# Two groups to a transfer between the phases of a graph network, and rings of eight in its node phases

## The chip, the cores and the metric

The kernel runs on one core of a Trainium2 chip. The metric is the device time of one execution in microseconds. The kernel before takes 10189.4 us, the median of three runs (10188.44 to 10206.15).

## What is computed

There are 50,000 nodes with 128 channels and 50,000 edges. Four graph layers follow one another, each added to its input and normalised over the channels: an equivariant message layer, a three-step GCN, a weighted sum over neighbours, and a GIN of three layers. GIN is the part that the change touches:

```python
h = x @ W_atom + b_atom;  ea = edge_attr @ W_bond + b_bond
for i in range(3):
    agg = segment_sum(relu(h[src] + ea), dst)
    z = ((1 + eps[i]) * h + agg) @ W1[i] + b1[i]      # 256 channels
    z = relu(batch_norm(z)) @ W2[i] + b2[i]           # 128 channels
    h = relu(batch_norm(z))
out = h @ W_out + b_out
```

A batch norm takes its mean and variance over all nodes, so each GIN layer is cut in two at each of them, and what lies between goes through HBM.

## The kernel before

All is float32. The nodes are padded to 50,176 and handled in G = 98 groups of 512 (W = 512 columns, P = 128 partitions, J = 4 tiles of 128 nodes). A group of 128 channels is a tile of 128 x 512, 256 KB, 2 KB a partition; GIN's 256 channels of a group are 512 KB, 4 KB a partition.

The program is a chain of phases with a barrier between them. Edge phases (`segment_sum`, `edge_sum`) gather rows with GpSimd's indirect DMAs and sum them by receiver; their loops have 14 groups in a round. Node phases go over the 98 groups. They are `norm_rows` (three times; a residual, a layer norm, in two of them a product as well), `gcn_rows` (twice), `gin_in` (layer 0) and `gin_next` (layers 1 and 2), which make the 256 channels and store them to `wide_cols`, `gin_middle` (three times), which loads them, applies the batch norm and relu, multiplies by the second matrix and stores `y_cols` (in layers 0 and 1 the rows `h` as well, for the next gathers), and `final_rows`, which loads `y_cols` and `x`, and makes the output. `gin_next` loads `y_cols` too.

Each engine runs its own program in a node phase. `paced(eng, *stages, ring)` writes it: one step for each group, in which each stage handles the group that lies its lead ahead (for loads) or behind (for stores). The steps of the middle are a hardware loop over `ring` steps at a time, with the steps before and after it written out. Step s of a phase on SyncE (SP), which issues all the loads and stores, is in `gin_middle`: the store of rows of group s-4 (layers 0 and 1), the store of y of group s-1, the load of the 256 channels of group s+3. A load into a slot of a ring waits until the group that had the slot has been used (`wait(sp, wide_down, 2 * (g - RING + 1))`), and every issue stands behind the waits ahead of it in SP's order.

All node phases share one constant, `RING = 4`: it is the number of slots of each of their tiles in SBUF and of their semaphores, and the number of steps in a round of `paced`. `norm_rows`, `gcn_rows` and their helpers `spread_sums` and `normalise` take it as well; their text does not change in the diff. In `spread_sums` the window of sums is loaded 6 groups ahead (`near`, L1651), shifted by GpSimd or ScalarE (`level`, L1661), transposed and multiplied by a one-hot matrix that VectorE makes (`select`, L1669). In `normalise` VectorE measures (L1731 to L1738), GpSimd raises to -0.5 (L1725), VectorE makes the shift (L1746), ScalarE applies both (L1753).

In `gin_middle` ScalarE's relu is L2170, TensorE's products L2200, VectorE's statistics L1957 and copy of y L2190; SP's issues are L2146 (load), L2150 (y) and L2154 (rows). In `final_rows` they are L2240 (y), L2242 (x), L2249 (output), with ScalarE's relu in L2261 and VectorE's sum in L2290. `y_cols` has the memory of `messages`, a scratch array that nothing else uses.

Of the kernel before, what the change touches and what calls it, by code (L numbers as in the profile page):

```python
# [24 lines left out]
P = 128  # L25
N = 50000
J = 4
G = (N + P * J - 1) // (P * J)
T = G * J
NP = T * P  # L30
W = J * P
# [1 line left out]
REST = N - FULL * T  # L33
LASTP = (N - (G - 1) * W) // J
PAD = NP - 1
RING = 4
SPAN = 7
BODY = 2 * SPAN
SPANS = G // SPAN
# [27 lines left out]
def x_rows(t, last=False):  # L67

    if last:
        return t[(G - 1) * W:N, :].rearrange("(p j) d -> p (j d)", j=J)  # L70
    return t[0:(G - 1) * W, :].rearrange("(g p j) d -> g p (j d)", p=P, j=J)


def loop(eng, body):
# [1885 lines left out]
def gin_in(nc, k, m, layer, h_rows, sums, wide_cols, stats):  # L1960

    with nc.cleanup_on_exit(), ExitStack() as ctx:
# [1 line left out]
        sb, ps, sem = ph.sb, ph.ps, ph.sem  # L1964
        h_in, u_t = (sb(n, [P, RING, W]) for n in ("h_in", "u_t"))
        u, wide_sb = sb("u", [P, 2, W]), sb("wide_sb", [P, RING, 2, W])
        came, stored = ([sem(f"{n}{r}") for r in range(RING)] for n in ("came", "stored"))
        u_made, u_turned, u_down, wide, wide_down, counted, passed_sp = (sem(n) for n in (
            "u_made", "u_turned", "u_down", "wide", "wide_down", "counted", "passed_sp"))
        spread_ps, spreads, window_in, level_in, choose_in, turn_in, down_in, spread_in = spread_sums(nc, k, ph, "r", sums, u_made, 1, banks=1)  # L1970
# [9 lines left out]
        @block.sync  # L1980
        def _(sp):
            def front(i, g, slot):
                wait(sp, u_made, g - RING + 1, passed_sp)
                sp.dma_start(h_in[:, slot, :], rows_of(h_rows, g)).then_inc(came[slot], 16)

            def back(i, g, slot):
                wait(sp, wide_down, 2 * g + 2, passed_sp)
                sp.dma_start(block_of(wide_cols, g), wide_sb[:, slot, :, :].rearrange("p h f -> p (h f)")).then_inc(stored[slot], 16)
            paced(sp, (back, -2), window_in(sp), (front, 4), ring=RING)
            for slot in range(RING):  # L1990
                sp.wait_ge(stored[slot], 16 * ((G + RING - 1 - slot) // RING))

        @block.vector
        def _(v):
# [15 lines left out]
        @block.scalar  # L2010
        def _(act):
            def turn_down(i, g, slot):
                wait(act, u_turned, g + 1)
                wait(act, wide, 2 * (g - RING + 1))
                nc.scalar.copy(u_t[:, slot, :], u_ps[:, :]).then_inc(u_down, 1)

            def wide_out(i, g, slot):
                wait(act, stored[slot], 16 * i)
# [24 lines left out]
def gin_next(nc, k, m, layer, affine, y_cols, sums, wide_cols, stats):  # L2043
# [3 lines left out]
    with nc.cleanup_on_exit(), ExitStack() as ctx:  # L2047
# [4 lines left out]
        came, stored = ([sem(f"{n}{r}") for r in range(RING)] for n in ("came", "stored"))  # L2052
# [11 lines left out]
        @block.sync  # L2064
        def _(sp):
            def front(i, g, slot):
                wait(sp, h_made, g - RING + 1, passed_sp)
                sp.dma_start(y_in[:, slot, :], block_of(y_cols, g)).then_inc(came[slot], 16)

            def back(i, g, slot):  # L2070
                wait(sp, wide_down, 2 * g + 2, passed_sp)
                sp.dma_start(block_of(wide_cols, g), wide_sb[:, slot, :, :].rearrange("p h f -> p (h f)")).then_inc(stored[slot], 16)
            paced(sp, (back, -2), window_in(sp), (front, 5), ring=RING)
            for slot in range(RING):
                sp.wait_ge(stored[slot], 16 * ((G + RING - 1 - slot) // RING))

        @block.scalar
        def _(act):
            def hidden(i, g, slot):
                wait(act, came[slot], 16 * (i + 1))  # L2080
                wait(act, u_made, g - 1)
                nc.scalar.activation(h_t[:, slot % 2, :], y_in[:, slot, :], ACT.Relu, bias=affine[:, 0, 1:2],
                                     scale=affine[:, 0, 0:1]).then_inc(h_made, 1)

            def wide_out(i, g, slot):
                wait(act, stored[slot], 16 * i)
# [34 lines left out]
def gin_middle(nc, k, m, layer, wide_cols, stats, y_cols, stats2, y_rows=None):  # L2121

    with nc.cleanup_on_exit(), ExitStack() as ctx:
# [7 lines left out]
        came, stored, rows_stored = ([sem(f"{n}{r}") for r in range(RING)] for n in ("came", "stored", "rows_stored"))  # L2131
# [10 lines left out]
        @block.sync  # L2142
        def _(sp):
            def front(i, g, slot):
                wait(sp, wide_down, 2 * (g - RING + 1), passed_sp)
                sp.dma_start(wide_in[:, slot, :, :].rearrange("p h f -> p (h f)"), block_of(wide_cols, g)).then_inc(came[slot], 16)  # L2146

            def back(i, g, slot):
                wait(sp, y_down, g + 1, passed_sp)
                sp.dma_start(block_of(y_cols, g), y_t[:, slot, :]).then_inc(stored[slot], 16)  # L2150

            def rows_out(i, g, slot):
                wait(sp, rows_down, g + 1, passed_sp)
                sp.dma_start(rows_of(y_rows, g), y_sb[:, slot, :]).then_inc(rows_stored[slot], 16)  # L2154
            paced(sp, *([(rows_out, -4)] if y_rows is not None else []), (back, -1), (front, 3), ring=RING)
            for slot in range(RING):
                sp.wait_ge(stored[slot], 16 * ((G + RING - 1 - slot) // RING))
                if y_rows is not None:
                    sp.wait_ge(rows_stored[slot], 16 * ((G + RING - 1 - slot) // RING))

        @block.scalar
        def _(act):
            act.wait_ge(affine_in, 1)

            def hidden(i, g, slot):
                par = slot % 2
                wait(act, came[slot], 16 * (i + 1))
# [12 lines left out]
        def _(v):  # L2180
            v_part(v)

            def part(i, g, slot):
                par = slot % 2
                wait(v, product, g + 1)
                group_stats(nc, stats2, 0, g, y_ps[par][:, :], isinstance(g, int) and g == G - 1).then_inc(counted, 1)
                wait(v, stored[slot], 16 * i)
# [24 lines left out]
def final_rows(nc, k, m, y_cols, stats2, x, out):  # L2212

    layer = LAYERS - 1
    with nc.cleanup_on_exit(), ExitStack() as ctx:
# [6 lines left out]
        came = [sem(f"came{r}") for r in range(RING)]  # L2222
# [13 lines left out]
        @block.sync  # L2236
        def _(sp):
            def front(i, g, slot):
                wait(sp, normed, g - 3, passed_sp)
                sp.dma_start(y_t[:, slot, :], block_of(y_cols, g)).then_inc(came[slot], 16)  # L2240
                wait(sp, summed, g - 3, passed_sp)
                sp.dma_start(x_in[:, slot, :], rows_of(x, g)).then_inc(x_came[slot], 16)  # L2242

            def back(i, g, slot):
# [10 lines left out]
        def _(act):  # L2255
            act.wait_ge(affine_in, 1)

            def norm(i, g, slot):
                wait(act, came[slot], 16 * (i + 1))
# [43 lines left out]
def program(nc, w, out):  # L2303
# [5 lines left out]
         "sum_r": scratch("sum_r", [P, NP]), "sum_s": scratch("sum_s", [P, NP])}  # L2309
    groups = [scratch(f"groups{n}", [G, P, W]) for n in range(2)]  # L2310
    messages, bonds = groups
    wide_cols = scratch("wide_cols", [G, P, 2 * W])
    y_cols = messages
    s1, sa, sb, x2, x3, own, h = (scratch(n, [NP, P]) for n in ("s1", "sa", "sb", "x2", "x3", "own", "h"))
    with ExitStack() as ctx:
        k = fixed_tiles(nc, ctx)
# [50 lines left out]
```

## Time and profile before

| what | value |
|---|---|
| median of three runs | 10189.4 us (10188.44 to 10206.15) |
| the profiled execution | 10198.95 us, its span 10197.3 us |
| mean granted TensorE clock | 0.898 |
| bytes moved, mean rate | 1889.39 MB, 185 GB/s |
| TensorE matmul, weight load | 77%, 55% of the span |
| VectorE, ScalarE, GpSimd | 66%, 51%, 53% of the span |

The span runs from the first to the last instruction, and the execution's own time is 1.65 us more. The profiled execution lies 9.55 us above the median. The twelve node phases take 3622 us of the span together. A DMA share is the mean busy share of the core's 16 DMA engines. Idle time of an engine is listed with what ended it; "issue" means that nothing the profile shows was waited for.

### The profile page before, as it was taken

Reading aid. Unit: us, or ns where it says so; the run is one execution under the profiler, and the core shown is the slowest. Engines: PE = TensorE matmul, PEld = TensorE weight load, DVE = VectorE, ACT = ScalarE, POOL = GpSimd, SP = SyncE. Lnnn points to the kernel's source line nnn. Section 1 sums busy time; section 2 is a strip of 40 time slices with the busy share of each in tenths; the row PEclk is TensorE's granted clock in tenths of the full one; section 3 lists DMA queues with packets and bytes.
Section 4 is the critical chain, followed back from the end, with each engine's and each line's share of the span. In section 5 each row is a group of like instructions: output and inputs, shape, how many; then the busy total and the mean of one; then the engine's idle time right before and its main releaser. Section 6 shows DMA issues by size and latency. Waiting matters only on the chain. (4 is left out here: it accounts for less than half of the span.)

```text
span 10197.3 us, 211610 instructions
## 1 busy us (share of the span) xinstructions
PE 7840.7 (77%) x43682; PEld 5615.9 (55%) x43683; DVE 6694.0 (66%) x20512; ACT 5159.8 (51%) x12754; POOL 5436.5 (53%) x7086
## 2 busy tenths in 40 slices
PE   5899966679957877876788879657985588656968
PEld 1344435556546756755567778556634564455626
DVE  7999962266586565567788658556744585456848
ACT  0266644434464465465467559424562266423758
POOL 0277757746467715715766756674307741375403
PEclk9999987889988999999999889778997799877996
DMA  0000015622266787788887339546894589746988
GB/s 6 1 3 3 3 28 185 200 59 84 86 228 192 207 279 225 207 262 262 256 259 246 103 105 305 181 150 223 287 358 136 152 304 334 242 150 198 322 283 297
DMA packets 966464, 1889.39 MB, mean 185 GB/s; under 512 B 178651, under 2 KB 181856, under 8 KB 965852
## 3 DMA queue, kind: packets, MB, share of 16 engines
q1 hardware_dynamic: 828124, 1650.72, 47.7%
q0 software_dynamic: 137984, 234.70, 9.6%
q8 instruction: 128, 2.10, 0.1%
q14 instruction: 228, 1.87, 0.1%
HBM read 1059.55 MB, written 825.20 MB: 185 GB/s over the span
## 5 line engine op out<-in xcount | busy, mean ns | idle before, releaser
L773 POOL DMA_INDIRECT rows<-h,idx x1568 | 1548.5, 988 | 503.3 <-issue 466.0
L877 DVE TENSOR_TENSOR acc<-acc,part 128x128 f32 (+1 forms) x2744 | 843.2, 307 | 1357.5 <-issue 569.6
L1661 POOL COPY level<-near 128x128 f32 x2352 | 733.3, 353 | 730.1 <-PE z L1680 530.0
L1700 PE MATMUL spread<-z,select 128*128 128x128 f32 x4704 | 689.9, 293 | 294.3 <-issue 166.2
L936 PE MATMUL in<-ident,rows 128*128 128x128 f32 x1176 | 265.6, 366 | 736.1 <-DMA rows<-h,idx 736.1
L1700 PEld LDWEIGHTS spread<-z,select 128*128 128x128 f32 x4704 | 610.2, 203 | 368.4 <-issue 224.7
L2200 PE MATMUL y<-wide_sb,w_gin 128*128 128x512 f32 x1176 | 586.7, 626 | 192.5 <-ACT wide_sb L2170 184.7
L489 PE MATMUL look<-table,lo_t 128*128 128x392 f32 x1568 | 698.5, 527 | 6.8
L265 POOL DMA_INDIRECT sorted_r<-out_rows,idx x392 | 377.2, 962 | 584.9 <-DVE idx L391 426.9
L1688 ACT COPY z<-z 128x512 f32<-128x512 f32 x784 | 455.3, 581 | 457.5 <-PE z L1680 452.1
L1725 POOL TENSOR_TENSOR inverse<-spread,minus_half 128x4 f32<-128x4 f32 x392 | 465.8, 1188 | 378.1 <-DVE spread L1738 378.1
L936 PEld LDWEIGHTS in<-ident,rows 128*128 128x128 f32 x1176 | 170.1, 181 | 805.8 <-issue 534.9
L2170 ACT ACTIVATE wide_sb<-wide_in,affine 128x512 f32<-128x512 f32 x588 | 446.1, 806 | 320.2 <-DMA wide_in<-wide_cols 245.6
L773 POOL DMA_INDIRECT rows<-sb,idx x392 | 384.5, 981 | 397.7 <-ACT idx L787 282.2
L923 PE MATMUL part<-equal,rows 128*128 128x128 f32 x2352 | 350.9, 295 | 316.4 <-issue 113.0
L773 POOL DMA_INDIRECT rows<-sa,idx x392 | 379.6, 968 | 382.3 <-ACT idx L787 270.5
L317 DVE TENSOR_SCALAR one_hi<-cols,hi 128x392 f16<-128x392 f16 x1568 | 578.7, 587 | 0.0
L1680 PE MATMUL z<-ident,level 128*128 128x128 f32 x3136 | 499.1, 284 | 92.8 <-POOL level L1661 74.0
L415 ACT COPY table<-run 128x392 f32<-128x392 f32 x782 | 379.4, 485 | 368.0 <-PE run L492 368.0
L1278 POOL DMA_INDIRECT rows<-h,idx x392 | 399.2, 1018 | 245.3 <-ACT idx L1286 140.8
L1669 DVE TENSOR_TENSOR select<-cols,place_r 128x512 f32<-128x512 f16 x686 | 487.4, 711 | 42.5 <-PEq L1233 26.6
L1753 ACT ACTIVATE o<-y,shift,inverse 128x128 f32<-128x128 f32 x1176 | 483.5, 482 | 48.8 <-DVE shift L1746 46.8
(365 smaller groups left out, 22299.4 us busy)
## 6 DMA issues: line engine op xcount, KB each, us to landing
near<-sum_r SPq DMA_DIRECT2D x686, 256.0 KB
wide_cols<-wide_sb SPq DMA_DIRECT2D x294, 512.0 KB
wide_in<-wide_cols SPq DMA_DIRECT2D x294, 512.0 KB
sum_r<-sum_sb SPq DMA_DIRECT2D x392, 256.0 KB, 2.2
own<-self_q SPq DMA_DIRECT2D x294, 256.0 KB
plus<-groups SPq DMA_DIRECT2D x294, 256.0 KB, 2.8
sum_r<-acc SPq DMA_DIRECT2D x294, 256.0 KB
groups<-y_t SPq DMA_DIRECT2D x294, 256.0 KB
```

Source lines behind the costliest of these rows:

```text
L317: nc.vector.tensor_scalar(one_hi[:, c, slot, :], k["cols16"][:, :], hi[c][:, ds(t)], None, ALU.is_equal).then_inc(done, 1)
L489: nc.tensor.matmul(look_ps[c][:, 0:T], lo_t[:, c, r, :], table[:, c, :], start=True, stop=False)
L773: nc.gpsimd.indirect_dma_start(rows[:, ring, j, :], None, table, bass.IndirectOffsetOnAxis(ap=idx[:, ring, j:j + 1], axis=0)).then_inc(cam ...
L877: nc.vector.tensor_tensor(to, to, of, ALU.add).then_inc(gathered, 1)
L1661: last = copy(level[:, slot % 2, j, :], near[:, slot, ds(spots[j], P)])
L1669: nc.vector.tensor_tensor(select[:, slot % 2, :, :], k["cols16"][:, 0:P].unsqueeze(1).to_broadcast([P, J, P]), k["place_" + c][:, ds(g * J ...
L1680: t = nc.tensor.transpose(z_ps[slot % banks][:, j * P:(j + 1) * P], level[:, slot % 2, j, :], k["ident"][:, :])
L1688: nc.scalar.copy(z[:, slot % 2, :, :].rearrange("p j d -> p (j d)"), z_ps[slot % banks][:, :]).then_inc(z_down, 1)
L1700: t = nc.tensor.matmul(spread_ps[par][:, j * P:(j + 1) * P], of[:, par, j, :], by[:, par, j, :], start=True, stop=True)
L1725: nc.gpsimd.tensor_tensor(inverse[:, slot, :], spread[:, slot, :], minus_half[:, :], ALU.pow).then_inc(raised, 1)
L1753: last = nc.scalar.activation(to[:, slot, j * P:(j + 1) * P], y[:, slot, j * P:(j + 1) * P], ACT.Identity, bias=shift[:, slot, j:j + 1], s ...
L2200: t = nc.tensor.matmul(y_ps[par][:, :], m["gin2"][:, layer, h, :], wide_sb[:, par, h, :], start=h == 0, stop=h == 1)
```

## The change

`RING` becomes 8 for all node phases, so the loop of every engine there has eight steps in a round. `wide_cols` and `y_cols` are laid out in pairs of groups, [49, 128, 2048] and [49, 128, 1024], and are stored and loaded a pair at a time: 1 MB with 8 KB a partition, and 512 KB with 4 KB. An even step issues the load of a pair of y (an odd one that of a pair of 256 channels, as its lead is 5), and a store goes out once the odd group of the pair is made. The leads of these loads go from 3 to 5 in `gin_middle` and from 5 to 6 in `gin_next`; that of `final_rows` stays 4. `final_rows` waited for group g-4 before it loaded group g, and now for g-8 or g-7. `y_cols` has memory of its own. What the engines compute is the same.

```diff
-RING = 4
+RING = 8
+PAIRS = RING // 2
+def pair_of(t, i, slot):
+    q = PAIRS * i + slot // 2
+    return t[q] if isinstance(q, int) else t[bass.DynSlice(q, 1)].rearrange("a p f -> (a p) f")
+def pairs_in(r):
+    return (G // 2 + PAIRS - 1 - r) // PAIRS
...
 # gin_in and gin_next, the store
             def back(i, g, slot):
-                wait(sp, wide_down, 2 * g + 2, passed_sp)
-                sp.dma_start(block_of(wide_cols, g), wide_sb[:, slot, :, :].rearrange("p h f -> p (h f)")).then_inc(stored[slot], 16)
+                if slot % 2:
+                    wait(sp, wide_down, 2 * g + 2, passed_sp)
+                    sp.dma_start(pair_of(wide_cols, i, slot), wide_sb[:, slot - 1:slot + 1, :, :].rearrange("p a h f -> p (a h f)")).then_inc(stored[slot // 2], 16)
...
 # gin_next, the load
-                wait(sp, h_made, g - RING + 1, passed_sp)
-                sp.dma_start(y_in[:, slot, :], block_of(y_cols, g)).then_inc(came[slot], 16)
+                if slot % 2 == 0:
+                    wait(sp, h_made, g - RING + 2, passed_sp)
+                    sp.dma_start(y_in[:, slot:slot + 2, :].rearrange("p a f -> p (a f)"), pair_of(y_cols, i, slot)).then_inc(came[slot // 2], 16)
-            paced(sp, (back, -2), window_in(sp), (front, 5), ring=RING)
+            paced(sp, (back, -2), window_in(sp), (front, 6), ring=RING)
...
 # gin_middle
             def front(i, g, slot):
-                wait(sp, wide_down, 2 * (g - RING + 1), passed_sp)
-                sp.dma_start(wide_in[:, slot, :, :].rearrange("p h f -> p (h f)"), block_of(wide_cols, g)).then_inc(came[slot], 16)
+                if slot % 2 == 0:
+                    wait(sp, wide_down, 2 * (g - RING + 2), passed_sp)
+                    sp.dma_start(wide_in[:, slot:slot + 2, :, :].rearrange("p a h f -> p (a h f)"), pair_of(wide_cols, i, slot)).then_inc(came[slot // 2], 16)
             def back(i, g, slot):
-                wait(sp, y_down, g + 1, passed_sp)
-                sp.dma_start(block_of(y_cols, g), y_t[:, slot, :]).then_inc(stored[slot], 16)
+                if slot % 2:
+                    wait(sp, y_down, g + 1, passed_sp)
+                    sp.dma_start(pair_of(y_cols, i, slot), y_t[:, slot - 1:slot + 1, :].rearrange("p a f -> p (a f)")).then_inc(stored[slot // 2], 16)
-            paced(sp, *([(rows_out, -4)] if y_rows is not None else []), (back, -1), (front, 3), ring=RING)
+            paced(sp, *([(rows_out, -4)] if y_rows is not None else []), (back, -1), (front, 5), ring=RING)
...
 # final_rows
             def front(i, g, slot):
-                wait(sp, normed, g - 3, passed_sp)
-                sp.dma_start(y_t[:, slot, :], block_of(y_cols, g)).then_inc(came[slot], 16)
-                wait(sp, summed, g - 3, passed_sp)
+                if slot % 2 == 0:
+                    wait(sp, normed, g - RING + 2, passed_sp)
+                    sp.dma_start(y_t[:, slot:slot + 2, :].rearrange("p a f -> p (a f)"), pair_of(y_cols, i, slot)).then_inc(came[slot // 2], 16)
+                wait(sp, summed, g - RING + 1, passed_sp)
                 sp.dma_start(x_in[:, slot, :], rows_of(x, g)).then_inc(x_came[slot], 16)
...
-    wide_cols = scratch("wide_cols", [G, P, 2 * W])
-    y_cols = messages
+    wide_cols = scratch("wide_cols", [G // 2, P, 4 * W])
+    y_cols = scratch("y_cols", [G // 2, P, 2 * W])
```

## Rows read from the trace of the kernel before

**Rows 1.** The page: a queue that brings code; packets, MB, share of 16 engines.
```profile
q14 instruction: 228, 1.87, 0.1%
```

**Rows 2.** Stretches of the twelve node phases in order; columns: stretch, length, PE, PEld, DVE, ACT, POOL busy (instructions), granted clock, DMA share, GB/s.
```profile
2790.00:3134.00 344.00, 195.20 (x1176) 167.46 (x1176) 290.96 (x1274) 209.62 (x490) 225.18 (x491) 0.82 0.68 224
3657.00:3894.00 237.00, 155.48 (x1176) 134.52 (x1176) 169.09 (x490) 190.65 (x588) 0.00 (x0) 0.98 0.95 326
4420.00:4671.00 251.00, 164.83 (x1176) 142.72 (x1176) 168.70 (x490) 190.42 (x588) 0.00 (x0) 0.93 0.92 307
5205.00:5560.00 355.00, 335.02 (x2450) 276.68 (x2450) 313.96 (x1470) 302.31 (x686) 224.92 (x490) 0.97 0.87 290
6105.00:6447.00 342.00, 324.86 (x2450) 278.28 (x2450) 278.86 (x1176) 303.74 (x686) 215.41 (x490) 0.97 0.90 301
6993.00:7347.00 354.00, 345.34 (x1960) 245.51 (x1960) 264.53 (x392) 210.93 (x392) 141.92 (x392) 0.98 0.87 290
7348.00:7641.00 293.00, 238.90 (x784) 116.25 (x784) 132.69 (x204) 194.83 (x294) 0.82 (x2) 0.98 0.97 350
8189.00:8500.00 311.00, 302.86 (x1568) 207.81 (x1568) 263.49 (x392) 223.17 (x392) 142.23 (x392) 0.98 0.95 330
8502.00:8794.00 292.00, 239.16 (x784) 116.41 (x784) 132.63 (x204) 194.84 (x294) 0.74 (x2) 0.97 0.97 351
9347.00:9657.00 310.00, 302.72 (x1568) 207.71 (x1568) 262.78 (x391) 223.02 (x392) 142.14 (x392) 0.98 0.95 331
9659.00:9935.00 276.00, 193.80 (x392) 68.33 (x392) 132.68 (x204) 148.62 (x196) 0.83 (x2) 0.97 0.84 279
9936.00:10193.00 257.00, 207.67 (x882) 154.23 (x882) 219.29 (x1085) 226.54 (x488) 99.36 (x101) 0.68 0.90 298
```

**Rows 3.** DMA queues from 1492 to 1496 us, small packets; packets, MB, share.
```profile
q1 hardware_dynamic: 976, 0.02, 12.1%
```

**Rows 4.** The waits: layer 0's middle (7390 to 7620), layer 2's (9700 to 9920).
```profile
ACT wide_sb L2170 <- DMA wide_in<-wide_cols: 59.3, 74, 1.9
...
ACT wide_sb L2170 <- DMA wide_in<-wide_cols: 83.6, 74, 3.0
```

**Rows 5.** Timeline of layer 2's middle; start, length, engine, what.
```profile
9799.75 0.34 SPq L2146 DMA_DIRECT2D wide_in<-wide_cols  x1
...
9803.12 0.68 DVE L2190 COPY y_t<-y 128x512 f32<-128x512 f32 x1
...
9804.72 0.34 SPq L2146 DMA_DIRECT2D wide_in<-wide_cols  x1
9804.89 1.52 ACT L2170 ACTIVATE wide_sb<-wide_in,affine 128x512 f32<-128x512 f32 x2 [1.74 <-DMA wide_in<-wide_cols]
```

**Rows 6.** The waits of the first `norm_rows`, 2850 to 3100 us.
```profile
DVE y L1867 <- issue: 10.0, 19, 0.5
```

**Rows 7.** The chain within `final_rows`, 9960 to 10180 us, longest pieces.
```profile
9968.32 4.44 DMA y_t<-groups
9976.16 4.38 DMA y_t<-groups
```

**Rows 8.** Timeline of VectorE in `final_rows`, three sums in a row.
```profile
9980.17 0.69 DVE L2290 TENSOR_TENSOR y<-out,x_in 128x512 f32<-128x512 f32 x1
...
9983.19 0.69 DVE L2290 TENSOR_TENSOR y<-out,x_in 128x512 f32<-128x512 f32 x1
...
9985.62 0.69 DVE L2290 TENSOR_TENSOR y<-out,x_in 128x512 f32<-128x512 f32 x1
```

**Rows 9.** A stretch of `segment_sum`, columns as in rows 2.
```profile
3360.00:3540.00 180.00, 149.73 (x1066) 124.90 (x1066) 99.72 (x254) 82.08 (x250) 136.71 (x143) 1.00 0.72 208
```

**Rows 10.** DMA queues in the stretch of rows 9; packets, MB, share.
```profile
DMA packets 20033, 37.52 MB, mean 208 GB/s; under 512 B 4000, under 2 KB 4000, under 8 KB 20033
...
q1 hardware_dynamic: 15480, 28.17, 50.7%
q0 software_dynamic: 4553, 9.35, 21.3%
```

More of the change, by code:

```diff
@@ L1966, in gin_in @@
         u, wide_sb = sb("u", [P, 2, W]), sb("wide_sb", [P, RING, 2, W])
-        came, stored = ([sem(f"{n}{r}") for r in range(RING)] for n in ("came", "stored"))
+        came, stored = ([sem(f"{n}{r}") for r in range(count)] for n, count in (("came", RING), ("stored", PAIRS)))
         u_made, u_turned, u_down, wide, wide_down, counted, passed_sp = (sem(n) for n in (
@@ L1986, in back @@
             def back(i, g, slot):
-                wait(sp, wide_down, 2 * g + 2, passed_sp)
-                sp.dma_start(block_of(wide_cols, g), wide_sb[:, slot, :, :].rearrange("p h f -> p (h f)")).then_inc(stored[slot], 16)
+                if slot % 2:
+                    wait(sp, wide_down, 2 * g + 2, passed_sp)
+                    sp.dma_start(pair_of(wide_cols, i, slot), wide_sb[:, slot - 1:slot + 1, :, :].rearrange("p a h f -> p (a h f)")).then_inc(stored[slot // 2], 16)
             paced(sp, (back, -2), window_in(sp), (front, 4), ring=RING)
-            for slot in range(RING):
-                sp.wait_ge(stored[slot], 16 * ((G + RING - 1 - slot) // RING))
+            for r in range(PAIRS):
+                sp.wait_ge(stored[r], 16 * pairs_in(r))
         @block.vector
@@ L2017, in wide_out @@
             def wide_out(i, g, slot):
-                wait(act, stored[slot], 16 * i)
+                wait(act, stored[slot // 2], 16 * i)
                 wait(act, counted, 2 * (g - RING + 1))
@@ L2051, in gin_next @@
         h_t, wide_sb = sb("h_t", [P, 2, W]), sb("wide_sb", [P, RING, 2, W])
-        came, stored = ([sem(f"{n}{r}") for r in range(RING)] for n in ("came", "stored"))
+        came, stored = ([sem(f"{n}{r}") for r in range(PAIRS)] for n in ("came", "stored"))
         h_made, u_made, wide, wide_down, counted, passed_sp = (sem(n) for n in ("h_made", "u_made", "wide", "wide_down", "counted", "passed_sp"))
@@ L2066, in front @@
             def front(i, g, slot):
-                wait(sp, h_made, g - RING + 1, passed_sp)
-                sp.dma_start(y_in[:, slot, :], block_of(y_cols, g)).then_inc(came[slot], 16)
+                if slot % 2 == 0:
+                    wait(sp, h_made, g - RING + 2, passed_sp)
+                    sp.dma_start(y_in[:, slot:slot + 2, :].rearrange("p a f -> p (a f)"), pair_of(y_cols, i, slot)).then_inc(came[slot // 2], 16)
             def back(i, g, slot):
-                wait(sp, wide_down, 2 * g + 2, passed_sp)
-                sp.dma_start(block_of(wide_cols, g), wide_sb[:, slot, :, :].rearrange("p h f -> p (h f)")).then_inc(stored[slot], 16)
-            paced(sp, (back, -2), window_in(sp), (front, 5), ring=RING)
-            for slot in range(RING):
-                sp.wait_ge(stored[slot], 16 * ((G + RING - 1 - slot) // RING))
+                if slot % 2:
+                    wait(sp, wide_down, 2 * g + 2, passed_sp)
+                    sp.dma_start(pair_of(wide_cols, i, slot), wide_sb[:, slot - 1:slot + 1, :, :].rearrange("p a h f -> p (a h f)")).then_inc(stored[slot // 2], 16)
+            paced(sp, (back, -2), window_in(sp), (front, 6), ring=RING)
+            for r in range(PAIRS):
+                sp.wait_ge(stored[r], 16 * pairs_in(r))
         @block.scalar
@@ L2079, in hidden @@
             def hidden(i, g, slot):
-                wait(act, came[slot], 16 * (i + 1))
+                wait(act, came[slot // 2], 16 * (i + 1))
                 wait(act, u_made, g - 1)
@@ L2085, in wide_out @@
             def wide_out(i, g, slot):
-                wait(act, stored[slot], 16 * i)
+                wait(act, stored[slot // 2], 16 * i)
                 wait(act, counted, 2 * (g - RING + 1))
@@ L2130, in gin_middle @@
         back_ps = [ps("back0", [P, 512]), ps("back1", [P, 512])] if y_rows is not None else None
-        came, stored, rows_stored = ([sem(f"{n}{r}") for r in range(RING)] for n in ("came", "stored", "rows_stored"))
+        came, stored, rows_stored = ([sem(f"{n}{r}") for r in range(count)] for n, count in (("came", PAIRS), ("stored", PAIRS), ("rows_stored", RING)))
         wide_down, product, y_down, counted, backed, rows_down, passed_sp = (sem(n) for n in (
@@ L2144, in front @@
             def front(i, g, slot):
-                wait(sp, wide_down, 2 * (g - RING + 1), passed_sp)
-                sp.dma_start(wide_in[:, slot, :, :].rearrange("p h f -> p (h f)"), block_of(wide_cols, g)).then_inc(came[slot], 16)
+                if slot % 2 == 0:
+                    wait(sp, wide_down, 2 * (g - RING + 2), passed_sp)
+                    sp.dma_start(wide_in[:, slot:slot + 2, :, :].rearrange("p a h f -> p (a h f)"), pair_of(wide_cols, i, slot)).then_inc(came[slot // 2], 16)
             def back(i, g, slot):
-                wait(sp, y_down, g + 1, passed_sp)
-                sp.dma_start(block_of(y_cols, g), y_t[:, slot, :]).then_inc(stored[slot], 16)
+                if slot % 2:
+                    wait(sp, y_down, g + 1, passed_sp)
+                    sp.dma_start(pair_of(y_cols, i, slot), y_t[:, slot - 1:slot + 1, :].rearrange("p a f -> p (a f)")).then_inc(stored[slot // 2], 16)
             def rows_out(i, g, slot):
@@ L2154, in rows_out @@
                 sp.dma_start(rows_of(y_rows, g), y_sb[:, slot, :]).then_inc(rows_stored[slot], 16)
-            paced(sp, *([(rows_out, -4)] if y_rows is not None else []), (back, -1), (front, 3), ring=RING)
-            for slot in range(RING):
-                sp.wait_ge(stored[slot], 16 * ((G + RING - 1 - slot) // RING))
-                if y_rows is not None:
+            paced(sp, *([(rows_out, -4)] if y_rows is not None else []), (back, -1), (front, 5), ring=RING)
+            for r in range(PAIRS):
+                sp.wait_ge(stored[r], 16 * pairs_in(r))
+            if y_rows is not None:
+                for slot in range(RING):
                     sp.wait_ge(rows_stored[slot], 16 * ((G + RING - 1 - slot) // RING))
@@ L2166, in hidden @@
                 par = slot % 2
-                wait(act, came[slot], 16 * (i + 1))
+                wait(act, came[slot // 2], 16 * (i + 1))
                 wait(act, product, g - 1)
@@ L2186, in part @@
                 group_stats(nc, stats2, 0, g, y_ps[par][:, :], isinstance(g, int) and g == G - 1).then_inc(counted, 1)
-                wait(v, stored[slot], 16 * i)
+                wait(v, stored[slot // 2], 16 * i)
                 if y_rows is not None:
@@ L2221, in final_rows @@
         out_ps = [ps("out0", [P, 512]), ps("out1", [P, 512])]
-        came = [sem(f"came{r}") for r in range(RING)]
+        came = [sem(f"came{r}") for r in range(PAIRS)]
         x_came = [sem(f"x_came{r}") for r in range(RING)]
@@ L2258, in norm @@
             def norm(i, g, slot):
-                wait(act, came[slot], 16 * (i + 1))
+                wait(act, came[slot // 2], 16 * (i + 1))
                 wait(act, product, g - 1)
```

## The prediction

> **What bounds the kernel now.** I first cut the span into its phases and read the twelve node phases, because everything that the change touches is there: they take 3622 us, and the other 6576 us keep their instructions [rows 2]. I read three columns of each row against its length.
>
> In six phases compute fills the phase, or nearly. In `gin_in` and both `gin_next` TensorE is busy 345 of 354, 303 of 311 and 303 of 310 us. In the second and third `norm_rows` it is 335 of 355 and 325 of 342. In the first `norm_rows` VectorE leads with 291 of 344 us at a DMA share of 0.68 [rows 2]. In both `gcn_rows` the DMA share is 0.95 and 0.92 and no engine comes near. In the middles of layers 0 and 1 the DMA engines are busy 0.97 of the time, at 350 GB/s. The middle of layer 2, which stores no rows, has 0.84 at 279 GB/s, and TensorE, VectorE and ScalarE are all under 200 of 276 us: nothing is full there.
>
> Then I read the waits of the middles. ScalarE stands 59 of 230 us for `wide_in` in layer 0, and 84 of 220 us in layer 2 [rows 4]. The timeline of layer 2 tells why. A load goes out at 9799.75, the relu that it frees starts at 9804.89, so 5.1 us later; the relu takes 1.5. A copy of y ends at 9803.80 and the next load goes out at 9804.72, 0.9 later, for the store stands between them in SP's order [rows 5]. With the product and the statistics between relu and copy, estimated at 3.3 us from the phase's busy times a group (193.8/98 for TensorE, 132.7/98 for VectorE, copy included), the loop is 5.1 + 1.5 + 3.3 + 0.9 = 10.8 us. Four slots share it: 2.7 us a group. The phase gives 276/98 = 2.8. So the ring of four and the latency of a load set this phase, not bandwidth.
>
> **What larger rows save.** A packet is one row of one partition. Small ones show what a packet costs without its bytes: 976 packets with 0.02 MB in 4 us of 16 engines at 12.1% are 7.9 ns each [rows 3]. A middle loads 98 x 128 = 12,544 rows of 4 KB and stores 12,544 of 2 KB; both halve, and of the 16 completion packets of each of 196 transfers half go. That is 12,544 + 1,568 = 14,112 packets fewer, x 7.9 / 16 = 7.0 us of all engines. `gin_next` saves the same, `gin_in` and `final_rows` half. Where an engine fills the phase (`gin_in`, `gin_next`) this is hidden under TensorE, and is counted at nothing; if that cover were gone, it would be worth at most 3.5 + 7 + 7.
>
> **The middles.** Layer 0 and 1: the DMA engines are busy 0.97 x 293 = 284 us. 7.0 off that, and with eight slots 2 us of the 9 idle ones: **-9 us each**, -18. From below the saving is 7.0 minus the longer last store (256 KB more, 0.7 us at 350 GB/s), so -6; from above all idle time goes too, -16.
>
> The Trainium skill ("DMA: Bandwidth & Descriptors", Specifications) gives a core about 358 GB/s of HBM. These phases' 350 and 351 GB/s lie at it. If bytes were the limit, the 98 MiB of a phase would take 287 us and the saving would be 6 each instead of 9; no row here holds the engines at more for long.
>
> Layer 2: the DMA engines are busy 0.84 x 276 = 232 us, 225 without the packets. The new ring has four pairs. A pair's load is issued when the pair four before it is done, so eight groups share one latency. A 1 MB load takes 512 KB longer, 1.5 us at 350 GB/s; 5.1 + 1.5, two relus of 1.5, and 3.3 + 1.4 + 0.9 behind them make 15.2 us for eight groups, 1.9 each. TensorE's 193.8/98 = 2.0 a group is as low. The DMA engines' 225/98 = 2.3 becomes the limit, and at the share of 0.97 that the other middles reach, the phase takes 225/0.97 = 232 us: **-44 us**. Above: at 350 GB/s its 77 MB take 220 us, -56. Below: the packets alone, -7.
>
> **The loop edges.** `RING` also doubles the rounds of every node phase. In the first `norm_rows` VectorE stands 19 times for 10.0 us with nothing to wait for before `y`, once a round: 0.53 us [rows 6]. In `final_rows` three sums start at 9980.17, 9983.19 and 9985.62 [rows 8]: 3.02 over the edge, 2.43 inside, 0.59 for an edge. VectorE's loop in the first `norm_rows` covers 84 groups in 21 rounds, and afterwards 72 groups in 9. The 12 rounds saved are worth 12 x 0.53 = 6.4, and 12 groups more are written out without register work: **-7**. In the second and third `norm_rows` TensorE covers most of an edge: I take half, -3 and -4. In `gcn_rows`, at a DMA share of 0.95 and 0.92, SP's edge hardly counts: -2 each, although deeper rings also free the loads from `mix`. Together **-18 us**; nothing from below, since every edge can be covered elsewhere, and 5 phases x 7 = -35 from above. Other waits on a slot's reuse are three or more groups old already in these phases, so eight slots give nothing there.
>
> **Ends of phases.** In `gin_in` and `gin_next` the last store is now 1 MB and leaves after the last group: 512 KB more, 1.5 us at 350 GB/s, three times, **+4.5 us**. First loads of pairs are under the batch norm's preparation or under the first windows.
>
> **final_rows.** Here both signs occur. 12 edges of 0.59 would be -7. But the chain through the phase is the load of y: 4.44 us from 9968.32, and the next link starts 7.84 us later, three groups on [rows 7]. That is 2.61 a group, and 257/98 = 2.62 is the phase. Its lead stays at 4 behind the store of group s-3, and on even steps it is now twice as large: 256 KB more, 0.7 us. Three groups then take 8.5 and the fourth, ruled by VectorE, 2.4: 10.9 for four, 2.73 a group, +10 us. Edge and late load partly share one wait. I take **0**, with -8 and +12 as its ends. What is late next would be the relu L2261, and with it TensorE and VectorE's sum.
>
> **Sum.** -18 (middles 0 and 1) - 44 (middle 2) - 18 (edges) + 4.5 + 0 = -75.5 us. The profiled execution, 10198.95 us, would become 10123.4. It lies 9.55 above the median of the runs, so the forecast is **10114 us**, 0.74% faster. A measurement of this kernel tells about 0.2%, 20 us, from no change.
>
> **Rivals.**
> - *The rings work and the loads overlap*, as summed: 10114 us. 0.56.
> - *Larger loads are only later loads.* If a 1 MB load holds up its first group as much as eight slots give back, middle 2 keeps its 2.8 us a group and saves the packets, as the others do: -7 x 3 - 18 + 4.5 = -34.5, 10155 us. For it speaks that latency rises with load (5.1 us in a phase with share 0.84); against it that three pairs stay in flight behind the one in use. 0.16.
> - *Everything at its upper end*: -32 - 56 - 35 + 4.5 = -118, 10071 us. For it: no engine is full in layer 2. 0.14.
> - *No change to speak of*: middle 2 as in the second rival, edges covered, `final_rows` at +12: -21 + 4.5 + 12 = -4.5, 10185 us. 0.07.
> - *Slower: the doubled rounds no longer fit where an engine keeps its code.* Then each jump back fetches. Twelve phases of 9 rounds are 108 jumps. The queue of code has 228 packets at 0.1% of 16 engines, 0.7 us each [rows 1]; with a latency of 5.1 - 1.5 = 3.6 us as the middle's load has beyond its bytes a jump would cost 4.3 us, 464 in all: 10189.4 - 75.5 + 464 = 10578 us. It decides from 75.5/108 = 0.7 us a jump. Against it: `segment_sum` has 1066 products in 180 us. The whole phase, 3134 to 3657, takes 523 us for 98 groups, so the stretch holds 34 groups or so, 31 products each, 440 in a round of 14. The largest new round has 2450/98 x 8 = 200 [rows 2, 9]. And in that stretch the two data queues hold all 20,033 packets, 15,480 + 4,553, none brings code [rows 10]. 0.07 with whatever else could slow it, such as a worse place of `y_cols` in HBM.
>
> The Trainium skill ("Runtime: NRT & Kernel Launch", Instruction fetch mechanics) says that a taken branch to a target outside the window of pages held makes the engine fetch before it goes on. By that rule the slower rival is real once a round outgrows the window; the trace agrees only that a round of about 440 products does not.
>
> **Range and chances.** Eight in ten: 10070 to 10165 us. It takes in the first three cases and leaves the last two out. Faster by over 0.2%: 0.86. Within: 0.07. Slower by over 0.2%: 0.07.
>
> **What will show it.** In the profile after, the middle of layer 2 should be near 232 us at a DMA share of 0.97 and over 325 GB/s, with ScalarE's wait for `wide_in` no longer four-slot idle but that of full DMA engines. The middles of layers 0 and 1 should be near 284 us with 14,112 packets fewer each. `gin_in` and `gin_next` should stay within 2 us. The first `norm_rows` should lose 7 us, with about 9 waits on "issue" before `y` where there were 19 or so. In `final_rows` the pair's load should take some 0.7 us longer and stand in the chain every fourth group. Packets on the queues of code in the middle of a node phase would show the slower rival. The prediction is wrong if middle 2 stays above 260 us, or if a phase that I count at nothing moves by more than 5 us.

## The result and the profile after

The changed kernel takes 10041.2 us (median of 4 runs, 10035.1 to 10047.2) against 10194.5 for the one before on the same chip. The ratio is 0.9848, interval 0.9831 to 0.9865: 1.5% faster. The sign was right, the size was not: the forecast was 10114 with a range down to 10070. The profiled execution's span fell from 10197.3 to 10033.4 us.

The stretches of the changed kernel that answer to [rows 2], columns as there: the first `norm_rows`, the middles of layers 0, 1 and 2, and `final_rows`.

```profile
2796.00:3135.00 339.00, 197.12 (x1176) 169.19 (x1176) 290.97 (x1274) 209.31 (x490) 225.04 (x491) 0.81 0.68 228
7319.00:7577.00 258.00, 224.41 (x784) 114.58 (x784) 132.59 (x204) 190.92 (x294) 0.72 (x1) 0.97 0.99 399
8437.00:8697.00 260.00, 225.45 (x784) 114.78 (x784) 132.67 (x204) 190.70 (x294) 0.83 (x2) 0.97 0.98 396
9560.00:9771.00 211.00, 182.79 (x392) 70.63 (x392) 132.68 (x204) 146.82 (x196) 0.83 (x2) 0.97 0.93 365
9772.00:10029.00 257.00, 213.53 (x882) 157.28 (x882) 217.04 (x1085) 222.08 (x488) 99.26 (x100) 0.65 0.85 298
```

The DMA share of the middles of layers 0 and 1 hardly moved (0.97 to 0.99, 0.97 to 0.98), but the bandwidth behind it rose from 350 to 399 GB/s and from 351 to 396. That pair of columns is the heart of the case: the same "busy" moved 14% and 13% more bytes a microsecond.

Below, phases are measured from barrier to barrier, by the instruction that clears the semaphores in each trace. Before and after, in us:

```
phase                 before   after  difference  forecast
norm_rows 1            345.0   339.0     -6.0        -7
gcn_rows 1, 2    238.5,253.1  240.4,241.0  +1.9,-12.1  -2,-2
norm_rows 2, 3   356.8,343.5  351.9,333.9  -4.9,-9.6   -3,-4
gin_in                 355.7   356.4     +0.7       +1.5
gin_next 1, 2    313.2,313.1  314.4,314.5  +1.2,+1.5   +1.5,+1.5
gin_middle 0           294.5   259.0    -35.5        -9
gin_middle 1           294.3   260.5    -33.8        -9
gin_middle 2           277.4   211.1    -66.3       -44
final_rows             260.7   261.9     +1.2         0
the other phases, together                -2.1         0
```

The three middles give 135.6 of the 164 us between the two profiles, where 62 were forecast. Phases whose code is the same differ between two profiles too: kernels that share a middle agree within 3.3 us in it, the first `norm_rows` differs by up to 7, the third by 5.5 and a `gcn_rows` by 16. A smaller difference between two profiles shows nothing by itself.

What a DMA engine spends on a megabyte tells more than its share. These are the rows of the data queue in a steady stretch of each middle: layer 0 before (7390 to 7620 us) and layer 2 before (9700 to 9920); packets, MB, share of 16 engines.

```profile
q1 hardware_dynamic: 34699, 84.26, 101.7%
...
q1 hardware_dynamic: 23247, 63.50, 87.5%
```

And after: layer 0 (7360 to 7550), with the line of all packets above it, and layer 2 (9600 to 9750).

```profile
DMA packets 21872, 79.69 MB, mean 419 GB/s; under 512 B 2429, under 2 KB 2429, under 8 KB 17004
...
q1 hardware_dynamic: 21869, 79.66, 102.6%
...
q1 hardware_dynamic: 10683, 58.34, 99.5%
```

Share x 16 x length / MB is the engine time of a megabyte. Before it is 1.017 x 16 x 230 / 84.26 = 44.4 us in layer 0 and 48.5 in layer 2. After it is 39.2 and 40.9. Of layer 0's 5.2 us the packets saved explain little: before there are 412 of them to a megabyte, after 275, and 137 x 7.9 ns is 1.1 us. The rest, 4.1 us a megabyte, is time in which an engine was booked as busy without being needed for the bytes; what it was is the question of the runs below. The 21,872 packets less the 17,004 under 8 KB are 4868, and 38 loads of 128 rows are 4864: a row of 8 KB is one packet.

In layer 2 the waits of ScalarE for `wide_in` [rows 4] shrank from 83.6 in 220 us to 30.5 in 150 us. TensorE (the first busy time of the second line) isn't full yet, with 137 of 150.

```profile
ACT wide_sb L2188 <- DMA wide_in<-wide_cols: 30.5, 31, 2.1
...
9600.00:9750.00 150.00, 137.26 (x299) 53.45 (x299) 95.70 (x149) 111.09 (x149) 0.00 (x0) 1.00 1.00 389
```

### The profile page after: what moved, and what is told of

The parts are those of the page before. It is cut to its first block and busy times, and to the rows that moved or that the text cites. A ratio compares the mean times of both kernels' runs of the same rounds, so it can differ in the third digit from the quotient of the medians.

```text
span 10033.4 us, 205058 instructions
## 1 busy us (share of the span) xinstructions
PE 7813.3 (78%) x43682; PEld 5623.0 (56%) x43683; DVE 6684.3 (67%) x20512; ACT 5142.9 (51%) x12754; POOL 5436.9 (54%) x7086
## 2 busy tenths in 40 slices
DMA packets 881892, 1890.32 MB, mean 188 GB/s; under 512 B 169243, under 2 KB 172448, under 8 KB 843548
## 5 line engine op out<-in xcount | busy, mean ns | idle before, releaser
L2218 PE MATMUL y<-wide_sb,w_gin 128*128 128x512 f32 x1176 | 564.0, 610 | 97.6 <-ACT wide_sb L2188 96.6
L328 DVE TENSOR_SCALAR one_lo<-cols,lo 128x128 f16<-128x128 f16 x1568 | 502.7, 489 | 0.0
```

Source lines behind the costliest of these rows:

```text
L328: nc.vector.tensor_scalar(one_lo[:, c, slot, :], k["cols16"][:, 0:P], lo[c][:, ds(t)], None, ALU.is_equal)
L2218: t = nc.tensor.matmul(y_ps[par][:, :], m["gin2"][:, layer, h, :], wide_sb[:, par, h, :], start=h == 0, stop=h == 1)
```

## The experiments

Three theories stood at first. **D, depth**: with too few loads on their way an engine waits inside a load's packets, so what helps is to issue loads earlier. **R, row size**: rows of 8 KB are read without stalls. **M, memory**: `y_cols` no longer lies where it did. e5, e6, e8 and e9 are single executions, so of them only the phases of the profile are used.

**e1: rings of eight alone.** Single groups, rows of 4 and 2 KB, y in its old memory.

```diff
-RING = 4
+RING = 8
-            paced(sp, (back, -2), window_in(sp), (front, 5), ring=RING)      # gin_next
+            paced(sp, (back, -2), window_in(sp), (front, 6), ring=RING)
-  ... (back, -1), (front, 3), ring=RING)                                   # gin_middle
+  ... (back, -1), (front, 5), ring=RING)
-                wait(sp, normed, g - 3, passed_sp)                           # final_rows
+                wait(sp, normed, g - RING + 1, passed_sp)
-                wait(sp, summed, g - 3, passed_sp)
+                wait(sp, summed, g - RING + 1, passed_sp)
```

> Rings and rounds of eight in every node phase, the leads of the changed kernel, but one group to a transfer, rows of 4 and 2 KB, and y in its old memory. Theory D (depth: packets of loads are long only while too few loads stand in the queues): the middles come to within 8 us each of the changed kernel's 258, 260 and 211 us, mean time of all a little above its 10041, about 10065. Theory R (row size: a row of 8 KB is read in one go without the stalls that two of 4 KB had): the middles of layers 0 and 1 stay at 285 to 293 us, layer 2's falls to about 232 by its ring, in all about 10110. Theory M (memory: it was the place of y beside the 256 channels): as R.

Measured: 10040.3 us, ratio 0.9835 (0.9818 to 0.9851), the same as the whole change within the interval. In the total, then, merging two groups to a transfer is worth nothing that can be measured. The middles took 265.1, 265.4 and 203.6 us. The rows of layer 0 (7360 to 7560) and layer 2 (9600 to 9760):

```profile
q1 hardware_dynamic: 33963, 82.42, 104.0%
...
9600.00:9760.00 160.00, 158.89 (x335) 56.46 (x334) 107.00 (x166) 126.29 (x167) 0.00 (x0) 1.00 1.03 408
```

That is 40.4 us a megabyte with small rows, and in layer 2 TensorE is busy 158.89 of 160 us: the phase has a new limit, which the pairs don't let it reach. Theory D holds; R and M explain at most the 6 and 5 us by which the changed kernel's first two middles are shorter.

**e2: pairs alone.** The changed kernel with rings of four.

```diff
-RING = 8
+RING = 4
-            paced(sp, (back, -2), window_in(sp), (front, 6), ring=RING)      # gin_next
+            paced(sp, (back, -2), window_in(sp), (front, 4), ring=RING)
-  ... (back, -1), (front, 5), ring=RING)                                   # gin_middle
+  ... (back, -1), (front, 3), ring=RING)
```

> Pairs to a transfer in the layout of the changed kernel with y in its own memory, but rings and rounds of four, leads 3 and 4. Theory D: the middles don't gain, or lose, since only two pairs fit in the ring: layer 0's 290 us or more, layer 2's 280 or more, in all 10190 or more. Theory R: the middles of layers 0 and 1 fall to 262 us or so, even in short rings, in all 10130 or less.

Measured: 10244.8 us, ratio 1.0040 (1.0028 to 1.0053), slower than before. The middles of layers 0 and 1 took 313.1 and 311.7 us. Layer 2's fell to 258.6, which neither theory had; `final_rows` rose to 270.0. The two signs can be read from the issues in the trace. With two pairs in the ring a load goes out 0.4 us after the relu that frees its slots; before, 4.4 us lay between them, for product, copy and store stood there. But from the issue of the load to the first relu that it frees it is now 6.7 us in layer 2 where it was 4.9, and 8.6 in layers 0 and 1 where it was 5.5 (means of the steady part). In layer 2 a steady group takes 2.54 us where it took 2.72; in layer 0, with the stores of rows beside it, 3.10 where it took 2.86. So theory D came true in layers 0 and 1 and in the total, and its "280 or more" for layer 2 didn't.

**e3: y_cols in its own memory.**

```diff
-    y_cols = messages
+    y_cols = scratch("y_cols", [G, P, W])
```

> The kernel before with y_cols in memory of its own, nothing else. Theory M: the middles fall by 25 us each, 10120 in all. Theories D and R: within 0.2% of the kernel before, middles within 2 us.

Measured: ratio 0.9992 (0.9983 to 1.0002), the middles 293.6, 292.3 and 275.3 us, 0.9 to 2.1 less than before, within what the same code varies by. M falls.

**e4: rounds of eight alone.** The rings stay at four slots.

```diff
+    turns = 2 if ring == RING else 1
+    size = ring * turns
-    begin = -((low - ring) // ring) * ring
-    end = (G - 1 - high) // ring * ring
+    begin = -((low - size) // size) * size
+    end = (G - 1 - high) // size * size
...
-            g = ring * i + q + lead
+            g = size * i + q + lead
-                part(i + (q + lead) // ring, g, (q + lead) % ring)
+                part(turns * i + (q + lead) // ring, g, (q + lead) % ring)
```

> The kernel before with its rings of four, but the hardware loops of all node phases written out eight steps to a round. If the edges of rounds are what the norm and GCN phases gain by: first norm_rows -6 us, second -4, third -8, final_rows -6, the middles within 3 us, in all about 10165. If it is the eight slots: those phases stay within 1 us and all is within 0.1% of before.

Measured: 10176.3 us, ratio 0.9968 (0.9957 to 0.9980). The `norm_rows` lost 8.3, 4.6 and 3.5 us, the middles moved by 1.2 at most, `final_rows` lost 1.8. So in the first two `norm_rows` the gain is the edges', as much as the whole change gives (6.0, 4.9); in the third the change gives 9.6, e1 5.0, and e3, which changes nothing there, 5.5, so no gain is shown in it. The 8 us expected there and the 6 of `final_rows` did not come. In the changed kernel's first `norm_rows` (2850 to 3100) the waits of [rows 6] are 8 where there were 19, and 6.2 us less:

```profile
DVE y L1879 <- issue: 3.8, 8, 0.5
```

The price of one is what it was, 0.5 us. With rounds of sixteen (e11, below) 3 waits and 1.4 us are left of them.

**e5, e6, e7, e9: the lead of the middle's load.** All are e1 with another lead and nothing else: 3, 4, 7 and 2.

```diff
-  ... (back, -1), (front, 5), ring=RING)                                   # gin_middle
+  ... (back, -1), (front, 3), ring=RING)                                   # e5; 4 in e6, 7 in e7, 2 in e9
```

> The kernel with rings of eight and single groups, but the load of gin_middle only 3 groups ahead, as before the change. Theory D1 (what counts is how many loads are on their way, by the step in SP's order at which they go out): the middles are back at 294, 294 and 277 us, though there are eight slots. Theory D2 (eight slots count, since they take away the waits on their reuse): they stay at 265, 265 and 204.

> The same, 4 groups ahead. Theory D1, by the loop of a load's latency and the work behind it shared by lead + 1 groups (10.8 us by 5 in layer 2, 11.45 by 5 in layers 0 and 1): layer 2's middle 98 x 2.16 + 8 = 220 us, those of layers 0 and 1 no longer set by the loop and near 265 to 272. Theory D2: 265, 265 and 204.

> The same, 7 groups ahead, the most that eight slots allow. With 5 groups ahead TensorE was busy 159 of 160 us in the middle of layer 2 and the DMA engines full in those of layers 0 and 1, so by theory D1 nothing is left to gain: the middles within 2 us of 265, 265 and 204, in all 10040. If loads in flight still shorten the packets, layers 0 and 1 fall to 260.

> Rings of eight, single groups, the load of gin_middle only 2 groups ahead. Theory W (an engine that waits with a load begun is booked as busy, so long packets and a high DMA share come from too few loads on their way): three groups share the loop, 10.8/3 = 3.6 us a group in layer 2, 361 us, and 370 or so in layers 0 and 1; the bandwidth falls below 290 GB/s, and yet a 4 KB packet of the loads takes more than the 188 to 201 ns of lead 3. Theory C (packets get long by the rate, as reads and writes contend in HBM): the phases slow down as much, but at the lower rate packets shorten towards 159 ns.

The middles in us, and the engine time of a megabyte as above (from rows like those below):

```
lead (slots)       middle 0   middle 1   middle 2   us a MB, layer 0 / layer 2
2 (8)  e9            377.1      371.8      358.0       50.1 / 48.8
3 (4)  before        294.5      294.3      277.4       44.4 / 48.5
3 (8)  e5            295.4      295.9      276.5       44.2 / 47.8
4 (8)  e6            266.1      266.8      232.2       40.5 / 44.4
5 (8)  e1            265.1      265.4      203.6       40.4 / 40.5
7 (8)  e7            262.9      263.1      199.5       40.4 / 40.0
```

Three things are to be read. Eight slots with the old lead (e5) give nothing at all, so it is the place of the issue in SP's order that counts, and slots only make room for it. The loop of [rows 5] holds: 10.8 us shared by lead + 1 groups gave 361 us for lead 2 and 220 for lead 4, against 358 and 232 measured. The steady groups show it better than the phases. From one group's relu to the next, layer 2 takes 3.63, 2.71 and 2.21 us with leads 2, 3 and 4; times 3, 4 and 5 that is 10.9, 10.8 and 11.1. Of the 12 us missed for lead 4, 7 are the start and end of the phase, which take 15 us where 8 were assumed. With lead 5 a group takes 1.92 us and TensorE is full. And the engines' time of a megabyte rises as the rate falls, in layer 0 from 44 us at 364 GB/s to 50 at 281. Contention (theory C) would have it fall. These are the rows of e9 (7370 to 7670) and e5 (7350 to 7570) in layer 0:

```profile
7370.00:7670.00 300.00, 206.29 (x648) 100.06 (x648) 104.08 (x162) 160.39 (x243) 0.00 (x0) 0.95 0.88 281
...
q1 hardware_dynamic: 34753, 84.28, 88.0%
```

```profile
7350.00:7570.00 220.00, 185.63 (x616) 90.34 (x615) 98.73 (x154) 152.78 (x231) 0.00 (x0) 1.00 1.00 364
...
q1 hardware_dynamic: 32970, 80.01, 100.4%
```

With lead 2 the engines of the first row stand at a share of 0.88 for 281 GB/s; e1 gets 412 for 1.04. By packets: a 4 KB row of a load takes 188 to 192 ns in the mean in the first two middles with lead 3, 231 to 237 with lead 2, and 162 to 164 with lead 4 or more, while the 2 KB rows of the stores there keep 84 or 85 ns with every lead. The packets in the trace say more than their mean: with every lead the median 4 KB packet takes 159 ns, and only a tail is longer. In the steady stretches of layer 0 packets over 200 ns are 20% with lead 2 (559 ns in the mean), 8% with lead 3, and under 1% from lead 4 on. In the stretch of e9 above, their excess over 159 ns adds up to 50 us of each engine's 300, and (50.1 - 40.4) us a megabyte times 84.28 MB over 16 engines is 51: the tail is all of the difference. Theory W stands, in that a DMA share counts as busy the waiting within a few load packets; what they wait for is not shown. Only layer 2 at lead 2 is not longer by much than at lead 3 (206 against 201 ns); its share falls instead, from 0.87 to 0.67.

e7's total is 10026.0 us, ratio 0.9826 (0.9810 to 0.9843); its middles are 2, 2 and 4 us shorter than with lead 5, a little more than expected. In layer 2 TensorE is busy all the time (9600 to 9750 us):

```profile
9600.00:9750.00 150.00, 149.99 (x322) 54.35 (x321) 103.53 (x162) 121.69 (x161) 0.00 (x0) 1.00 1.04 414
...
ACT wide_sb L2170 <- DMA wide_in<-wide_cols: 22.9, 61, 0.5
```

ScalarE's waits for `wide_in` are left but hold up nothing.

**e8: `final_rows` with the load 6 ahead.**

```diff
-            paced(sp, (back, -3), (front, 4), ring=RING)
+            paced(sp, (back, -3), (front, 6), ring=RING)
```

> The changed kernel, with final_rows loading 6 groups ahead instead of 4. If the pair of y that comes late is what eats the gain by the edges there (my prediction): 262 falls to 254 us or so, VectorE's 217 to 219 us of work plus 35 of start and end. If the pair has nothing to do with it: 262 stays.

Measured: 253.7 us where the changed kernel has 261.9 (its total, a single execution, was 10048.3). The late pair is only part of that: with single groups and lead 4 the phase takes 257.2 to 258.3 us in the five kernels that have it (e1, e5, e6, e7, e9), and with single groups and lead 6 253.0 (e10). So the pair costs some 3.8 us at lead 4, and the other 4 or 5 are the two groups more of lead. In the changed kernel's chain (9810 to 9900 us) the load of y takes longer than in [rows 7]:

```profile
9839.57 5.63 DMA y_t<-y_cols
9859.73 5.77 DMA y_t<-y_cols
```

That is 1.2 to 1.4 us more than 4.4, twice what I gave it, but the links are 20 us apart and not 7.8. With e8 no wait for a load of y is left in ScalarE's list, and in the 253 us VectorE is busy 217 and ScalarE 229:

```profile
9792.00:10045.00 253.00, 203.69 (x882) 150.79 (x882) 216.87 (x1085) 228.97 (x490) 99.36 (x101) 0.68 0.89 305
```

**e10 and e11: the parts put together.** e10 keeps pairs in layers 0 and 1, has single groups and lead 7 in layer 2, and single groups 6 ahead in `final_rows`; e11 adds rounds of sixteen steps by the edit of e4.

```diff
-                gin_next(nc, k, m, layer, m["affine"], y_cols, d["sum_r"], wide_cols, stats)
-            gin_middle(nc, k, m, layer, wide_cols, stats, y_cols, stats2, h if layer < LAYERS - 1 else None)
-        final_rows(nc, k, m, y_cols, stats2, x3, out)
+                (gin_next if layer < LAYERS - 1 else gin_next_single)(
+                    nc, k, m, layer, m["affine"], y_cols, d["sum_r"], wide_cols if layer < LAYERS - 1 else wide_last, stats)
+            if layer < LAYERS - 1:
+                gin_middle(nc, k, m, layer, wide_cols, stats, y_cols, stats2, h)
+            else:
+                gin_middle_single(nc, k, m, layer, wide_last, stats, y_last, stats2)
+        final_rows(nc, k, m, y_last, stats2, x3, out)
```

> The best parts together: rings of eight; pairs where the DMA engines set the phase (layers 0 and 1, lead 5), single groups in layer 2, whose middle TensorE sets (lead 7), and final_rows on single groups 6 ahead. By the phases measured: 259 and 260 us for the first middles, 200 for the third, 253 for final_rows, in all about 10015. If pairs in layer 1 disturb layer 2's gin_next: 10020 or more.

> The same with the hardware loops of the node phases written out sixteen steps to a round. If an edge costs 0.5 us where VectorE or SP sets the phase: 5 or 6 rounds fewer in each, first norm_rows -3 us, others -1 to -3, in all about 8 us less than the mixed kernel. If rounds outgrow what an engine holds of its code: one or more node phases slower by over 10 us.

e10: 10030.8 us, ratio 0.9828 (0.9808 to 0.9849), above the 10015 expected, though each edited phase came out as expected (259.9, 261.3, 200.4, 253.0). What it lacks lies in phases that it doesn't edit: its two `gcn_rows` took 245.7 and 251.2 us. Over the thirteen profiles these two phases range from 236.4 to 252.5 and from 236.4 to 253.1 us with no order by edit (the kernel before and e3 differ by 9.4 in the second; e6 and e7, with the same code there, by 16.1 in the first), so neither can be read to better than some 16 us. e11: 10006.6 us, ratio 0.9816 (0.9800 to 0.9833), the lowest median of all, but its interval overlaps that of e10 and e7. By phase the first `norm_rows` took 324.8 (338.2 in e10) and `final_rows` 247.9 (253.0), both more than the edges were expected to give; what else did it is not shown. The packets on the queues of code rose from 457 in e10 to 584, and in the second `norm_rows` from 21 to 48, most of them within its rounds. So rounds of sixteen do bring more code, but no node phase grew by over 3 us: no run here shows a price for it.

## Why the prediction was wrong in size

The change went the way that was forecast, but to 10041.2 us, below the range of 10070 to 10165. The terms that failed are those of the three middles, -62 together where -135.6 was measured, and they failed for one reason.

- **"The DMA engines are busy 0.97 x 293 = 284 us. 7.0 off that, and ... 2 us of the 9 idle ones: -9 us each."** This is the step that failed; it measured -35.5 and -33.8. I took a share for work. Of the 284 us part was waiting in the packets of loads (21 of 230 us in the stretch of [rows 4], by the tail over 200 ns), and e9, e5, e6 and e1 show that it comes and goes with the lead. So the first two middles weren't full; like the third they were set by the loop of a load's latency, 11.45 us for four groups (2.86 us from relu to relu), and e5 against e6 shows it: one group more of lead, 29 us less. I had worked out this loop for layer 2 and not asked for it in layers 0 and 1.
- **"The DMA engines' 225/98 = 2.3 becomes the limit ... 232 us: -44 us."** The same mistake with the right mechanism: 211.1 us. The ring's loop was read rightly, with 1.9 us a group for eight slots in pairs where 2.01 was measured, but the floor that I put under it was made of the same waiting. The real floor is TensorE, near 200 us, which single groups reach (e1, e7) and pairs don't.
- **The bound from above, -16 and -56.** The -56 came from 350 GB/s, the rate seen, as a ceiling, and the -16 from the share of 0.97, with only its idle part to win. The changed kernel does 419 GB/s in layer 0. The Trainium skill ("DMA: Bandwidth & Descriptors", Specifications) gives about 358 GB/s as a core's limit, and this case's trace does not agree: the measurement decides. Under Measured, the same page of the Trainium skill says that 358 GB/s is what each of two cores gets when both stream, and that its higher figures are for one core with the other idle; no run here shows what the other core did.
- **Packets.** 14,112 fewer in a middle and `gin_next`, half in the two others, are 84,672; the page's count fell from 966,464 to 881,892, by 84,572, with 100 more of code. The price fits too: e1 has small rows and is 6.1 and 4.9 us slower in the two middles than the changed kernel, for a forecast of 7.0 less 0.7 (up to 2 us of it could be the place of `y_cols`, by e3). So the change as named, two groups to a transfer, is worth 11 us there, and loses 7.5 in layer 2 and 3.8 in `final_rows` against single groups, which is 11 as well. The whole gain comes from the rings, the leads and the rounds.
- **Edges.** Forecast -14 in the `norm_rows`, -20.5 measured, of which e4 has 16.4 by rounds alone. The first came to -6.0 for -7, with 8 waits where "about 9" were forecast; the third's -9.6 isn't settled, since e3, which changes nothing there, has -5.5. The -12.1 of the second `gcn_rows` is within that phase's scatter.
- **Ends of phases.** +4.5 forecast, +3.4 measured. Each of the three differences is within what the same code varies by; in `gin_in` the five kernels with pairs lie at 356.1 to 357.0 us and all others at 355.0 to 356.0, so there a small cost is seen.
- **final_rows.** 0 forecast, +1.2 measured, and the nearness is partly luck. I set 12 edges at -7 against a late pair at +10. The edges alone gave -1.8 (e4), edges and eight slots -2.6 (e1), and the pair +3.8 on top. The signs were right, both sizes were two to four times too large, and they cancelled. The 8.2 us of e8 are the pair's 3.8 and what a longer lead gives by itself.
- **Rivals.** No run shows that code fetches slowed anything. The steady stretch of layer 0 after had 3 packets on the queues of code, which I had named as the sign, and the phase is 35.5 us shorter all the same. "Larger loads are only later loads" is what e2 shows with short rings in layers 0 and 1, but not in layer 2, which gained 18.8 us.

The upper rival at 10071 was the nearest. Its price for the middles, -88, was still 48 short, for the reason of the first point.

## What to carry to other kernels

When a phase stands at a high DMA share, divide the share by the bytes before calling it full. If one phase spends 44 us of engine time on a megabyte and another 40 with the same rows, part of its share can be waiting for its own loads, and issuing them a step or two earlier costs one number, and the slots to hold them. Where SP issues in order, it is the lead that counts: slots behind an unchanged lead give nothing (e5), and each group of lead shares the same loop of latency until an engine is full. Merge transfers only where packets set the time and the ring holds several of the merged ones.

## What the runs showed of the hardware

- An engine's busy share includes waiting within the packets of a load: at 281 GB/s it read 0.88, at 412 GB/s 1.04, and a 4 KB packet of a load went from 231 to 162 ns in the mean as loads were issued earlier (e9, e1). The median stayed at 159 ns; a tail of long packets, in the steady stretches of layer 0 20% of them at lead 2 and under 1% from lead 4 on, made the difference. Those of stores kept their 84 ns for 2 KB.
- One core moved 419 GB/s between HBM and SBUF for 190 us with rows of 8, 4 and 2 KB, and 412 with rows of 4 and 2 KB.
- A jump back in a round cost VectorE 0.5 us in the first `norm_rows`. Rounds of sixteen steps raised the packets of code from 457 to 584 (e10, e11) without lengthening a node phase by over 3 us.
- The two `gcn_rows` vary by 16 us from one profile to the next. Why stays open.
